# Block ends without GpSimd's drain, and a later copy of the scores in the front stage of a graph layer

**Profile.** One profiled execution on the slowest core, in us unless ns is written; L12 is line 12 of the kernel. 1 busy time (PEld: TensorE's weight loads), 2 busy tenths in 40 slices (PEclk: granted clock), 3 DMA queues, 4 the chain that ended last, 5 costly groups with the idle time before them and its releaser, 6 DMA issues. The chain is left out here.

```text
span 1915.1 us, 35078 instructions
## 1 busy us (share of the span) xinstructions
PE 1370.6 (72%) x10997; PEld 1242.7 (65%) x10997; DVE 1033.0 (54%) x3568; ACT 590.8 (31%) x1125; POOL 965.1 (50%) x1001
## 2 busy tenths in 40 slices
PE   5634675775776776675765668882799999989585
PEld 3333665775665675665664667772799888879474
DVE  5445667767777667666676665653222222232166
ACT  4352214214313314214213202220344444434341
POOL 0177777777777777777777601666122222222100
PEclk9756876887886777886776878785899999999797
DMA  7465546556546546546546305587222222242362
GB/s 229 148 179 179 151 143 192 139 160 194 159 143 191 158 141 194 165 124 191 153 132 183 100 18 153 165 269 191 75 66 71 83 84 86 83 149 66 123 224 93
DMA packets 164611, 275.20 MB, mean 144 GB/s; under 512 B 35266, under 2 KB 113838, under 8 KB 162542
## 3 DMA queue, kind: packets, MB, share of 16 engines
q0 software_dynamic: 47552, 130.73, 23.6%
q1 hardware_dynamic: 91692, 104.59, 17.6%
q10 hardware_dynamic: 25234, 38.21, 6.4%
HBM read 230.68 MB, written 43.16 MB: 143 GB/s over the span
## 5 line engine op out<-in xcount | busy, mean ns | idle before, releaser
L779 POOL DMA_INDIRECT rows<-xn_rows,srcT x784 | 761.5, 971 | 328.6 <-issue 235.3
L1146 PE MATMUL g_pA<-g_place,rows 128*128 128x128 f32 x3136 | 381.5, 288 | 46.3 <-DVE g_place L986 46.3
L1146 PEld LDWEIGHTS g_pA<-g_place,rows 128*128 128x128 f32 x3136 | 378.8, 204 | 50.0 <-DVE g_place L986 50.0
L1573 POOL DMA_INDIRECT results<-x_res,x_place x108 | 106.2, 983 | 342.9 <-DVE x_res L1636 342.9
L1031 ACT ACTIVATE g_onehot<-g_low,g_one 128x1024 bf16<-128x1024 bf16 x98 | 112.5, 1148 | 435.7 <-PE g_pR L1078 332.4
L1558 ACT ACTIVATE x_hid<-x_pH,b_sb 128x128 f32<-128x128 f32 x432 | 158.2, 368 | 243.6 <-PE x_pH L1597 218.9
L986 DVE TENSOR_SCALAR g_place<-g_ramp,relT,g_alphaS 128x128 f32<-128x128 f32 x784 | 218.1, 358 | 10.9 <-DVE g_basew L971 8.3
L1603 PE MATMUL x_pY<-w_sb,x_hid 128*128 128x256 f32 x864 | 215.8, 393 | 8.1 <-DVE x_res L1636 8.1
L1597 PEld LDWEIGHTS x_pH<-x_xT,w_sb 128*128 128x128 f32 x1728 | 211.7, 194 | 14.3 <-issue 8.0
L1597 PE MATMUL x_pH<-x_xT,w_sb 128*128 128x128 f32 x1728 | 214.3, 278 | 3.5 <-issue 2.0
L1078 PE MATMUL g_pR<-score_bits,g_onehot 128*128 128x49 bf16 x2352 | 102.7, 209 | 117.3 <-ACT g_onehot L1031 83.8
(11 more groups left out here) (291 smaller groups left out, 1642.0 us busy)
## 6 DMA issues: line engine op xcount, KB each, us to landing
g_attr<-in_attr_turned SPq DMA_DIRECT2D x14, 1792.0 KB, 8.4
g_low<-low_digits ACTq DMA_DIRECT2D x98, 256.0 KB
x_rows<-rows_by_expert SPq DMA_DIRECT2D x109, 129.0 KB, 2.0
rows<-xn_rows,srcT POOLq DMA_INDIRECT x784, 3.0
f_res<-results SPq DMA_DIRECT2D x13, 896.0 KB
w_sb<-in_w ACTq DMA_DIRECT2D x18, 512.0 KB, 4.8
w_sb<-in_w SPq DMA_DIRECT2D x14, 512.0 KB, 11.3
xn_rows<-rows SPq DMA_DIRECT2D x7, 903.0 KB, 4.8
```

Source lines behind the costliest of these rows:

```text
L779: pool.indirect_dma_start(s.rows[:, t % RING, :], None, s.xn, bass.IndirectOffsetOnAxis(ap=s.srcT[:, t:t + 1], axis=0)).then_inc(ring[t % ...
L1146: last = pe.matmul(sums_of(n)[:, c, :], s.rows[:, (t + m) % RING, c * P:(c + 1) * P], place[:, n % 4 * WT_TILES + m, :], start=(m == 0 and ...
L1573: pool.indirect_dma_start(s.results, bass.IndirectOffsetOnAxis(ap=place[:, 0:1], axis=0), res[:, :], None).then_inc(res_out, 16)
```

**Old kernel.**

| What | Value |
|---|---|
| median of three runs | 1912.4 us (1912.31 to 1919.67) |
| profiled execution, its own time | 1916.9 us |
| its span in the trace | 1915.1 us |
| mean granted TensorE clock | 0.813 |
| busy: PE, DVE, ACT, POOL | 1370.6, 1033.0, 590.8, 965.1 us |
| the 784 gathers (POOL) | 971 ns each, 328.6 us idle before them, of which 235.3 us are issue and 86.1 us the wait for the first |
| first gather starts, last ends | 88.01 us, 1092.03 us |
| a gather, from issue to landing | 3.0 us (median) |

**Computes.**

```python
xn = _layernorm(x)
z = xn @ W.T
logits = z[src] @ a_src + z[dst] @ a_dst + e_feat @ a_e
alpha = segment_softmax(leaky_relu(logits, 0.2), dst)
gnn = segment_sum(alpha[:, None] * z[src], dst)
x = x + gnn + mix(xn)                    # kv of normalised heads, applied to xn, plus xn
h = _layernorm(x)
top2 of h @ gate_w + gate_b; moe = sum(softmax(top2) * expert_mlp(h))
out = x + _layernorm(h + moe) * gamma + beta
```

**Change tried.** All six blocks are made without the drain of GpSimd at their end. In the front, VectorE copies the scores of turn i - 2 after the second tile of turn i, where it copied those of turn i - 1 after the seventh tile of turn i; in the last turn, the scores of the last but one turn are still copied after the seventh tile.

```diff
@@ front, sort_edges, edges_to_nodes, node_update, experts, final_norm
-        block = ctx.enter_context(nc.Block())
+        block = ctx.enter_context(nc.Block(no_gpsimd_drain=True))
@@ front, VectorE, in the loop over tiles q of turn i
                     if k >= LATE and (k - LATE) % 2 == 1:
                         copy(k - LATE)
-                    if q == 6 and i:
+                    if q == 1 and i >= 2:
+                        beside(i - 2)
+                    if q == 6 and i == TURNS - 1:
                         beside(i - 1)
                 if i + 2 < TURNS:
                     aggregate(i + 2, last)
```

**Forecast.** The prediction took the front and the block ends to lie on the path that sets the end: 1912.4 less 8 (front) less 11.4 (drain) gives 1893 us, range 1886 to 1904.

**Outcome.** The edit saved 1.0% of the run time.

The changed kernel takes 1896.13 us in the median of five runs (1893.41 to 1898.22), beside 1912.34 us for the kernel before (1908.76 to 1919.67). The ratio is 0.9899 with a 95% interval of 0.9883 to 0.9916, so the change makes it faster, by about 1%. The two profiled executions lie 23.5 us apart in their spans (1915.1 and 1891.6 us); each is a single execution, and the one of before was among its slower ones.

What follows compares the result with a forecast made beforehand.

Steps and rivals of the forecast that it cites:

- both causes: Front: VectorE's transpose wait delays the next turn's statistics, 8 us net; two block ends: GpSimd's drain, 11.4 us.
- The front's mechanism: Front: VectorE waits 14.6 us for column transposes before closing statistics, so ScalarE waits 12.3 us for means and variances.
- the front's term: Front: four turns fall from 9.8 to about 7.3 us, 10 us less, with 2 us taken back: 8 us.
- 2 us were taken back: End of the front: the last three stores of normalised rows follow more closely, and the stage ends when they land.
- What the front saves reaches the end of the edges: Gathers after the front: they run back to back for 1004 us, so the front's saving reaches the end.
- The drain's term: Two block ends where GpSimd had just scattered: 5.7 us excess at each put down to the drain, 11.4 us.
- that baseline: Block end where GpSimd had been idle for 50 us: next block began 2.06 us after VectorE's last work.
- the landing had also been guessed at 3.0 us: Experts' start: the landing takes the gather's 3.0 us, so GpSimd resumes about 7.7 us after it.

**Why the prediction was right, and where its terms were off.**

The forecast was 1893 us, range 1886 to 1904; measured were 1896.13 us and a ratio of 0.9899. The direction and both causes hold: the time went at two places, the front's turns, where VectorE held back the next turn's statistics, and the ends of the two blocks in which GpSimd had just scattered and its drain was waited for. The drains removed alone gave a ratio of 0.9942, the later copy alone 0.9931, and in the traces neither touched the place of the other.

**The front's mechanism holds.** The claim was that VectorE's wait for the column transpose holds back the next turn's statistics, for which ScalarE then waits. With all drains kept and the copy moved just behind the closing of the statistics, VectorE waited not much less than before (12.3 us, 14.6 us before), but ScalarE's waits between the turns for the means and variances fell from 12.3 to 1.8 us, the turns went from 9.8 us to 6.5 to 6.8 us, and the first gather started at 75.26 us, as with the full change (75.31 us). So it is the order behind the wait, not the wait.

**The size of the front's term was too small: 8 us were counted, 12.7 us were gained.** Two steps failed. The turns were put at 7.3 us, with a closing aggregate and root left between them; measured were 6.51 us in every turn, with TensorE busy throughout, so these are done while it is still at the turn's last tiles. And the forecast put the whole excess of a turn of 9.8 us, 3.3 us, down to the wait, for which TensorE stood idle for only 1.8 us. The other 1.5 us went because TensorE's granted clock fell from 1.00 to 0.50 after it had resumed, so that the work of a turn took 8.0 us instead of 6.5 us; with no idle time in the turns the clock stayed at 1.00. That is some 7 us of idle time and 6 us of clock in four turns, less half a microsecond by which the first of them began later. Besides, 2 us were taken back for three stores that crowd at the end. That price did not arise, as the last three stores were no closer than before: they were issued over 9.94 us in both traces, and from the issue of the last store to the first load of the block of edges it took 6.30 us before and 6.35 us after.

The 12.7 us belong to these two traces. In four traces with the old front the turns took 9.8 us where the clock fell and 8.4 us where it didn't, after the same 1.8 us of idle time; it fell in four, three, two and two turns, four in the trace before. On the mean of the four traces with each front, the first gather starts 11.5 us earlier. Why the clock fell in some of these turns only stays open.

**What the front saves reaches the end of the edges.** The node update began 12.87 us earlier, beside 12.70 us for the first gather. That is as forecast.

**The drain's term was too small per end and lacked a cost.** The forecast took 5.7 us for each of two ends, the excess of the gap there over the 2.06 us at an end where GpSimd had long been idle. The gaps shrank by 8.11 us ahead of the experts and 7.34 us ahead of the final norm, 15.5 us instead of 11.4 us. The step that failed is that baseline: the 2.06 us ahead of the node update belong to that place (2.11 us without its drain), while the final norm begins 0.41 us after VectorE's last work once the drain is gone. Ahead of the experts the landing had also been guessed at 3.0 us; a repeated scatter showed 1.82 us after the end of the record, and the whole gap without the drain was 2.61 us, where the forecast had left about 5 us. The Trainium skill, "Perfetto Trace Analysis", section "DMA Instruction — SWDGE (GPSIMD)", says that the record of such a transfer ends when its descriptors have been generated and not when the data has moved; the 1.82 us agree with it.

**What the drain is.** With all drains kept and only GpSimd's wait for its scatters moved to ScalarE, so that GpSimd came to its drain earlier, the gap ahead of the experts fell from 10.72 to 8.84 us. The drain does not wait for the landing and then take its time; it takes about 8 us from GpSimd's arrival (an estimate: the 8.84 us less 0.79 us, which is what the gap of 2.61 us without the drain leaves when the landing's 1.82 us are taken off). No row of a trace shows the drain itself, only the gap that goes with it. Where GpSimd arrives 50 us before the others, no cost of it shows: with the drain removed only at the two ends behind scatters, both gaps fell as they did with all six removed.

**What the forecast did not see: part of the gain is given back in the experts.** In the two traces they took 5.2 us longer between GpSimd's first transfer there and their last instruction. Of these, 2.4 us are shown to come with the missing drain. Without the drain ahead of them, GpSimd paused once in the loop, 5.2 us idle ahead of the 16th scatter of results instead of 2.85 us, and the loop, whose tiles follow one another by way of these scatters, moved back by 2.2 to 2.5 us. All four kernels without that drain showed the pause, and none of the four with it. One more scatter ahead of the experts moved it to the 15th, so it doesn't belong to the loop; in all four traces it stands ahead of GpSimd's 899th transfer, so it fits the count of its transfers. A set time is not ruled out: GpSimd was ready for that transfer 1317.0 to 1317.9 us after the start of the first gather in all four. What GpSimd does in the pause, and what the drain has to do with it, stays open. The Trainium skill, "DMA: Bandwidth & Descriptors", section "SWDGE vs HWDGE vs iDMA", says that GpSimd appends the descriptors to rings held in SBUF; a pause by count would fit such a ring, but no run here shows that it is one. The rest of the 5.2 us is not shown to come with the drain: from the first scatter of results to the last, the four kernels with the drain took 437.0 to 438.0 us, and the four without it, less the 2.4 us of the pause, 436.2 to 439.4 us.

**The sum.** In the two traces 12.7 us from the front, 15.5 us from the two ends, 5.2 us given back and half a microsecond of smaller shifts make the 23.5 us between the spans. The forecast's 8 and 11.4 us came close to the measured change because two terms taken too small stood against a cost left out, and that is luck. The medians differ by 16.2 us only: the traced execution of before (1916.9 us) lies 4.6 us above its median, that of after (1893.41 us) 2.7 us below.

**What to carry to other kernels.**

When an engine waits in its own order for something that nobody needs soon, look at what stands behind the wait: a cheap copy of 0.17 us held the statistics of the next turn, and putting it behind them brought the first gather forward by some 10 to 14 us, whether the wait went or stayed. Count what follows a short idle time too: here 1.8 us without work were mostly followed by 1.5 us at the lower clock. The cost of the drain at a block's end showed only where GpSimd, which bears it, had arrived late, so find such ends first, and measure the baseline at the same place instead of borrowing it from another end. A drain removed can also return as a pause later, so compare the next stage's length as well as the gap.

**What the runs showed of the hardware that was not expected.**

The drain of GpSimd took about 8 us from its arrival (an estimate from gaps of 8.84 and 2.61 us and a landing of 1.82 us), and GpSimd's wait for its scatters, put ahead of it, added 1.9 us. Without it GpSimd paused 2.4 us once, ahead of its 899th transfer in four traces. After 1.8 us without work in the old front, TensorE's granted clock fell from 1.00 to 0.50 in 11 of 16 turns, and the turn took 1.5 us longer. That makes the old front unsteady: in four kernels that share it the first gather started at 85.2 to 89.1 us, while four with the statistics freed lay between 75.3 and 76.2 us.
